# Order of ScalarE's weight splits in the opening of a state-space kernel on eight cores

### What does this kernel compute?

```python
xn = _layernorm(x)                                   # x: 1 x 1024 x 512
proj = einsum('bsd,ed->bse', xn, in_proj_w)          # gate | hs, B, C | dt
hBC = silu(causal_conv4(hBC) + conv_b)               # 4 taps per channel
dt = clip(softplus(dt + dt_bias), 0, 100)            # 128 heads
A_dt = dt * -exp(A_log);  A_cum = cumsum(A_dt)       # chunks of 128
Y = (C B^T * L) (hs dt) + C (states of earlier chunks) * exp(A_cum) + hs * D
s = groupnorm(Y * silu(gate)) * norm_w @ out_proj_w.T
g = silu((silu(xn @ W_gate.T) * (xn @ W_up.T)) @ W_down.T)
out = x + s * g
```

### What was edited?

ScalarE's splits of the first three slots are put in another order. Before: `in 1`, copy of dt, `ffu 0` k=0, first tap, Abs, Exp, +1, read of the first bank, `ffu 0` k=1 to 3, Ln, `c 0`, Exp, `in 2`. After: `in 1`, copy of dt, `ffu 0` k=0 to 2, first tap, Abs, Exp, `ffu 0` k=3, +1, read of the first bank, `c 0`, Ln, `in 2`, Exp. On VectorE C's last step in group 0 comes after the first of the three later taps of tile 1 rather than after all three; in the other groups it stays where it was.

```diff
+            second_slot = [POS[w] for w in slot_weights(1)]
...
                 act.activation(e_z, e_z, ACT.Exp, scale=-1.0).then_inc(pro_act, 1)
+                split_high(second_slot[4])
                 act.wait_ge(pro_act, 3)
                 act.activation(u_z, e_z, ACT.Identity, bias=1.0).then_inc(pro_act, 1)
                 read_job(0, 1)
...
                 act.activation(dt, u_z, ACT.Ln).then_inc(pro_act, 1)
-                split_high(POS[("c", 0)])
+                split_high(POS[("in", 2)])
                 act.wait_ge(pro_act, 5)
                 act.activation(inv, dt, ACT.Exp, scale=-1.0).then_inc(pro_act, 1)
...
-                    second_slot = [POS[w] for w in slot_weights(1)]
                     split_high(second_slot[0])
                     act.wait_ge(dt_mm, 1)
                     act.activation(e_z, proj[1][:, :], ACT.Copy).then_inc(dt_out, 1)
-                    split_high(second_slot[1])
+                    for j in second_slot[1:4]:
+                        split_high(j)
                     act.wait_ge(params, 4)
                     first_tap(0)
                     exponentials()
-                    for j in second_slot[2:5]:
-                        split_high(j)
+                    split_high(second_slot[5])
                     logarithms()
-                    for w in slot_weights(2):
-                        split_high(POS[w])
...
                                              scalar=cv[:, 5 * n + j:5 * n + j + 1], in1=u[n % 2][:, back:S],
                                              op0=ALU.mult, op1=ALU.add).then_inc(taps, 1)
-                c_silu(s)
+                    if j == (0 if s < SG else K - 2):
+                        c_silu(s)
```

### Where does the old version spend its time?

The page is one execution under the profiler, slowest core; times in us unless marked ns, Lnnn a source line. Parts: engine busy times, 40 slices in busy tenths (PEclk is TensorE's granted clock), DMA queues, the critical chain, the costliest instruction groups (busy, mean ns, idle before and its releaser), DMA issues.

```text
span 745.8 us, 13139 instructions; the slowest of 8 cores (741.6 to 745.8 us)
## 1 busy us (share of the span) xinstructions
PE 730.2 (98%) x3752; PEld 611.6 (82%) x3752; DVE 630.2 (85%) x712; ACT 454.9 (61%) x703; POOL 564.3 (76%) x385
## 2 busy tenths in 40 slices
PE   8989899999999999999999999999999999999998
PEld 7768788788888888888888888888888888888874
DVE  5788888898898888888898888888898888888865
ACT  3765757476646676476746676467646676567630
POOL 2677677568983899668993899668993899658970
PEclk9999999999999999999999999999999999999999
DMA  6525423212330233212240233312240233322360
GB/s 165 170 75 177 146 88 107 92 58 85 108 147 29 85 115 128 98 58 86 92 163 29 85 114 109 120 56 79 92 170 29 86 103 97 144 95 82 105 208 18
DMA packets 20949, 76.31 MB, mean 102 GB/s; under 512 B 2704, under 2 KB 3344, under 8 KB 19600
## 3 DMA queue, kind: packets, MB, share of 16 engines
q1 hardware_dynamic: 19008, 65.98, 26.7%
q10 hardware_dynamic: 1872, 9.50, 3.3%
HBM read 75.15 MB, written 0.33 MB: 101 GB/s over the span
## 4 chain that ended last, share of the span: by engine, by line
PE 83%; DVE 5%; DMA 3%; issue 3%; ACT 2%; POOL 2%; ACTq 0%; DVEq 0%; SPq 0%; POOLq 0%
PE proj L1163 46%; PE bank L1152 10%; PE bank L1258 10%; PE flip L1316 7%; PE bank L1266 3%; DMA raw<-weights 2%; PE flip L1318 2%; PE proj L1178 2%; POOL w_lo L447 1%; PE bank L1163 1%; DVE u L1007 1%; ACT w_hi L551 1%; PE bank L1271 1%; DMA u<-x 1%; PE proj L1303 1%
## 5 line engine op out<-in xcount | busy, mean ns | idle before, releaser
L447 POOL TENSOR_TENSOR w_lo<-raw,w_hi 128x512 fp32r<-128x512 f32 x219 | 324.4, 1510 | 51.7 <-ACT w_hi L551 51.7
L1007 DVE SCALAR_TENSOR_TENSOR u<-proj,cv,u 128x1021 f32<-128x1021 f32 (+2 forms) x216 | 276.1, 1278 | 18.3 <-ACT u L614 2.2
L486 POOL TENSOR_TENSOR xw_lo<-xw,xw_hi 128x896 fp32r<-128x896 f32 x63 | 134.7, 2138 | 86.3 <-ACT xw_hi L678 86.3
L1163 PE MATMUL proj<-xn_hi,w_lo 128*128 128x512 f32 x568 | 156.3, 397 | 3.5 <-POOL w_lo L447 2.7
L1163 PE MATMUL proj<-xn_lo,w_hi 128*128 128x512 f32 x568 | 152.8, 391 | 0.0
L1163 PE MATMUL proj<-xn_hi,w_hi 128*128 128x512 f32 x568 | 152.4, 390 | 0.0
L551 ACT ACTIVATE w_hi<-raw 128x512 fp32r<-128x512 f32 x225 | 127.9, 621 | 38.8 <-DMA raw<-weights 36.4
L685 ACT ACTIVATE th<-u 128x1024 f32<-128x1024 f32 x72 | 76.1, 1057 | 111.7 <-DVE u L1007 111.7
L1015 DVE SCALAR_TENSOR_TENSOR u<-th,u 128x1024 f32<-128x1024 f32 x72 | 129.5, 1799 | 8.8 <-ACT th L685 8.8
L1163 PEld LDWEIGHTS proj<-xn_lo,w_hi 128*128 128x128 f32 x568 | 107.2, 189 | 22.9
L1163 PEld LDWEIGHTS proj<-xn_hi,w_hi 128*128 128x128 f32 x568 | 106.7, 188 | 22.4
(11 more groups left out here) (191 smaller groups left out, 865.8 us busy)
## 6 DMA issues: line engine op xcount, KB each, us to landing
raw<-weights SPq DMA_DIRECT2D x115, 512.0 KB, 3.7
cum_rows<-cum_heads ACTq DMA_DIRECT2D x8, 1024.0 KB, 7.7
cum_rows<-weights_out SPq DMA_DIRECT2D x2, 1024.0 KB, 6.6
u<-weights SPq DMA_DIRECT2D x2, 512.0 KB, 5.9
u<-x SPq DMA_DIRECT2D x2, 256.0 KB, 5.7
u<-x ACTq DMA_DIRECT2D x2, 256.0 KB, 6.0
th<-weights SPq DMA_DIRECT2D x1, 512.0 KB, 5.1
th<-x ACTq DMA_DIRECT2D x1, 256.0 KB, 9.5
```

What stands on the lines that cost most here:

```text
L447: pool.tensor_tensor(w_lo[:, j % RING, :], raw[:, j % (2 * RAW_PAIRS), :], w_hi[:, j % RING, :].bitcast(F32), ALU.subtract).then_inc(lo_po ...
L486: pool.tensor_tensor(xw_lo[:, :, c:c + P], xw[:, t % 2, :].rearrange("p (z c) -> p z c", c=P), xw_hi[:, :, c:c + P].bitcast(F32), ALU.subt ...
L1007: dve.scalar_tensor_tensor(out=u[n % 2][:, back:S], in0=proj[n % 2][:, 0:S - back], scalar=cv[:, 5 * n + j:5 * n + j + 1], in1=u[n % 2][:, ...
L1163: last = mm(d, a[:, k, :], v[:, k, cols], start=(j == 0 and k == 0), stop=(j == 2 and k == KT - 1))
```

### What were the times without the change?

| what | value |
|---|---|
| time, median of 3 | 748.08 us (746.98 to 750.04) |
| profiled execution | 747.71 us, span 745.8 us on core 0 |
| spans of the cores | 741.6 to 745.8 us |
| busy of the span | PE 98%, DVE 85%, POOL 76%, ACT 61% |
| 30 to 37.5 us | PE busy 7.50 us, clock 1.00 |
| 37.5 to 46 us | PE busy 6.36 of 8.50 us, clock 0.90 |
| 46 to 56 us | PE busy 9.15 of 10.00 us, DVE 9.36, clock 0.91 |
| 56 to 67 us | PE busy 10.56 of 11.00 us, clock 1.00 |

### Did it help?

Run time went down by 0.51%.

The changed kernel takes 744.53 us (median of 5, 743.85 to 745.22) against 748.08 us: 3.55 us less, ratio 0.9949, 95% interval 0.9932 to 0.9966. The profiled execution took 743.92 us, its longest span is 742.1 us on core 5 (before: 745.8 us on core 0), and the spans of the eight cores now lie between 739.5 and 742.1 us where they lay between 741.6 and 745.8.

What follows compares the result with a forecast made beforehand. TensorE bounds the kernel and starves where the change acts. It gains about 2.9 us at the first turn, VectorE only about 1.8 by its next weighing; 748.1 less 2.6 is 745.5 us, range 743.4 to 748.2.

Steps and rivals of the forecast that it cites:

- C's end: On VectorE, moved behind the first tap: takes 1.3 us or more of taps off TensorE's wait; second tile's taps end 0.65 us later.
- The first turn: On TensorE: set by the factors, not TensorE, near 53.5 us instead of 56.44; TensorE gains about 2.9 us there.
- What bounds the stage: TensorE starves, waiting 1.26 and 0.68 us for GpSimd's low parts; GpSimd could start them at 32.7 us instead of 35.7.
- The third tile's product: On TensorE: at about 42.2 us instead of 44.84, at full clock, ending near 47.7 instead of 51.7.
- The first tap and the logarithm: On ScalarE: tap slips about 1 us as raw weights land near 30 us; logarithm, one split fewer ahead, slips 0.5 us.
- VectorE's shorter passes: The next passes behind the logarithm, 2.28 us each beside GpSimd, should shorten; no size given.
- The suffix sums: On GpSimd: expected to end near 51 us instead of 52.46.
- The step that was mis-sized: VectorE gains only about 1.8 us by its next weighing, against TensorE's about 2.9 us at the first turn.
- The low clock: TensorE runs the third tile at granted clock 0.91 over 46 to 56 us, costing about 1.2 us.
- Later waits for weights: After VectorE's next weighing, later waits for weights may give some of the gain back; no size given.
- The way to a slower kernel: Taps and softplus chain shift by ScalarE's block; TensorE, idle ahead of the turn, drops its clock there: 749.6 us.
- ScalarE's block on raw weights: In the slower case, ScalarE blocks on raw weights for 2 us or more, shifting taps and softplus chain by that.

### Why was the prediction right?

**The main cause.** In the kernel before, TensorE runs dry twice near 41 to 45 us, because ScalarE makes the high parts of the split weights behind the softplus chain, and GpSimd's low parts, which are what the high parts leave of the raw weights, follow late. TensorE's clock falls there, and the third tile's product comes late and slow. With it come the exponentials of the decay factors, which the first turn needs (the first product with a turned tile, B of group 0 against C). C's end, the last step of C's silu, is needed there too and is ready hardly sooner. The change removes the shortage and, at once, the limit that would have followed it. Both halves are needed: the new order of splits alone took 747.34 us (ratio 0.9978, 0.9947 to 1.0009), C's end alone 747.74 us (0.9997, 0.9987 to 1.0007), both 744.53 us (0.9949, 0.9932 to 0.9966).

Once C's end is moved, most of what is won is clock. With the weights as late as before, C's end moved and TensorE kept busy in its two waits by useless transposes, the kernel took 746.22 us (0.9969). The span of the median core (the median of the eight in an execution, and of those the median over the executions) went from 744.00 us to 743.55 with C's end alone, to 741.52 with the transposes added and to 740.60 with the whole change: 0.45 us for C's end, 2.0 for the clock, 0.9 for the earlier weights. The first turn, counted from the bias pass of the step sizes (VectorE's first pass of the softplus, near 29 us; medians of the eight profiled cores), went from 27.90 to 26.70, 25.99 and 25.04 us in the same four kernels. The last step goes with GpSimd's suffix sums, on which the decay factors wait: they end 23.26 us behind the bias pass with the transposes and 22.31 in the whole change, and the turn follows 2.73 us later in both.

**What bounds the stage.** The prediction said that TensorE starves there for GpSimd's low parts, which wait for ScalarE's high parts. Right: both waits, 1.26 and 0.68 us on core 0, are gone on all cores. With only the two splits ahead of the first tap (ScalarE's first step of the convolution) moved, and C's end, the kernel took 745.37 us, with the first turn 0.19 us later than in the whole change.

**The third tile's product** was put at 42.2 us instead of 44.84 and came at 42.71; it ended at 48.38 where 47.7 was forecast. The step that was left out is a new wait: the first tap slipped, VectorE's read of the first feed-forward bank went from 36.52 to 37.65 us, and TensorE waits 0.76 us for it.

**The first tap and the logarithm** were to slip by 1 and 0.5 us; from core 0 before to core 5 after they slipped by 1.14 and 0.40. ScalarE waits 2.25 us for raw weights issued near 26.8 us, as argued from 3.7 us for a pair to land. Over all cores, counted from the bias pass, the slips are larger: the first tap went from 0.91 to 2.62 us (median), the pass behind the logarithm from 9.90 to 10.86, so 1.7 and 1.0 us. Six cores waited 2.25 to 2.90 us for the weights, two only 0.42 and 0.76 us.

**VectorE's shorter passes** were right in kind. The three passes behind the logarithm took 2.28, 2.28 and 2.10 us before, with GpSimd making low parts beside them, and take 1.23, 1.92 and 1.23 us after, on core 5 and within 0.03 us on all eight. They do not all run without GpSimd: a low part starts at 40.04 us, 0.7 us before the first of them ends, and takes 1.81 us where the five in a row took 1.27 each; the second pass starts beside it at 41.02 us. The Trainium skill, "VectorE: DVE Perf Modes", section "Two Vector instructions with no wait between them", speaks of a second SBUF read interface that VectorE shares with GpSimd. These rows agree with that, though no run here isolates it.

**The first turn** was put near 53.5 us, set by the exponentials; it came at 53.67, released by them, 2.77 us earlier where 2.9 was forecast (2.86 by the medians from the bias pass). The suffix sums were put near 51 us and ended at 50.94.

**The step that was mis-sized** is what TensorE keeps of this. The prediction let VectorE limit it: 1.8 us at its next weighing, hence 2.6 us in all and 745.5 us. That pass (`cb_lo`) went from 59.58 to 57.04 us, 2.54 us earlier (2.48 by the medians from the bias pass), and the time fell by 3.55 us. The interval of the ratio allows 2.5 to 5.1 us, so 2.6 lies just inside it. The chance of 0.68 had gone to a time within 0.5% of the one before, and it came out 0.51% lower. The low clock was sized too small, 1.2 us, from one core at 0.91. With C's end alone moved, cores at 0.91 reach the first turn 1.5 us later than cores at full clock (27.46 against 25.97 us) and cores at 0.82 2.4 us later (28.36). Four of the eight cores of the kernel before stood at 0.82, and in 39 executions of it none of 312 cores had a mean clock of 0.999 or more over its span, where 36 of 40 did in the changed kernel.

**Later waits for weights** were to give some back, and did: TensorE's waits for low parts between the first turn and the second group's add up to 0.97 us before and 2.00 after (medians), and the gain of 2.86 us at the first turn is 2.36 at the second.

**C's end** was said to take 1.3 us or more of taps off the wait. It takes more. With the splits alone TensorE waits 2.51 us for it, its sixteen products then take 3.41 us (median) instead of 2.02, and by the second group's turn 2.5 us are lost; keeping TensorE busy in that wait wins 1.9 of them back (1.3 us on the median core over all executions).

**The way to a slower kernel**, a clock that falls ahead of the turn instead, happened on one core of eight, core 1: its sixteen products took 3.65 us, and its lead at the first turn (24.88 us behind the bias pass against 27.26 before) was gone at the second group's (111.48 against 110.59). ScalarE's block on raw weights, put at 2 us or more there, did occur (2.25 us on core 5, up to 2.90), but cost the first tap less than that, since before it waited 2.06 us at that place for TensorE anyway.

**What stays open.** In the profiled executions the median core gains 2.4 us by the second group's turn, while the time falls by 3.55. The slowest core does not explain it by its clock: before it was core 0, at 0.91, with the earliest first turn of all but the longest stretch between the two turns, 85.6 us. That stretch takes 83.3 to 85.6 us before and 83.6 to 86.6 after, with 0 to 2.1 us of waits for low parts that differ from core to core; what decides them was not tried. Over all executions the two gains lie closer together: 3.4 us on the median core and 3.7 on the longest (746.40 to 742.70).

### What carries over to other kernels?

When the critical engine runs dry, price its wait and the slower clock behind it, and on all cores: one trace showed 0.91 and others of the same execution 0.82. Ask which input would release the next step if this one came earlier; here, on the four cores at 0.91, two limits 0.1 us apart hid each other, and either cure alone gave nothing that the times could tell. A few useless instructions in a wait are a cheap test for how much of a loss is clock, but they only move the loss if another long wait follows.

### What did the runs show of the hardware?

TensorE's granted clock fell from 2.4 to 1.2 GHz in a wait or within 1.6 us behind it. In the kernel before it fell behind a wait of 1.26 us, with little work behind it, on four cores ahead of a second wait and on four in that one (0.68 us) or just after it; elsewhere it fell behind one wait of 2.5 us. Products of 128x512 then took 628 ns, single ones up to 774, instead of 390. With the same wait on each core of one execution it fell on some and not on others: on all eight with a wait of 2.5 us at the turn in the new order of splits alone, on four of eight with such a wait in the kernel before with TensorE kept busy earlier, on four of eight with C's end alone moved, and on one of eight behind the 1.26 us that the changed kernel waits at the turn. The Trainium skill, "TensorE: Matmul & The Clock Gate", section "HAM oscillation — how this bites in real kernels", describes a kernel with waits between bursts, after which each burst starts at the low clock. The rows agree that a burst behind a wait can start so, but here not every one did. Sixteen transposes in the two waits of the kernel before kept all eight cores at 1.00 over 37.5 to 56 us, and twenty in the wait of 2.5 us kept the sixteen products of the turn at 2.02 us on all eight.

VectorE and GpSimd lengthened each other's passes where both of VectorE's inputs lay in SBUF: its passes over 128x1024 took 2.28 us beside a row of low parts and 1.23 us alone, and a low part of 128x512 took 1.81 us where it overlapped two such passes. Beside VectorE's taps, which read one input from PSUM, five low parts took 1.27 us each, and the three taps took 4.05 us, as they did before with GpSimd idle for most of them.
